# An LSTM stage's four passes in one program, with their inputs prepared two steps ahead

## What was changed

All four passes stand in one block. A pass is an object with its own semaphores, all of which are allocated at once. `xs` has two slots for each u, and the high and low parts are made for the step two further on, across the border of two passes as well. There are two sets of split weights; the next pass's raw weights are fetched by a transfer during the pass before, and GpSimd splits them into the set that is not in use. The turns of passes 1 and 3 are unrolled by two, and the first and last turns of every pass stand outside the loop. ScalarE's table of functions is loaded ahead of the first weight split, which is now one instruction instead of two.

```diff
-        xs = [[take(W, dt=F32R) for _ in range(2)] for _ in range(2)]
+        xs = [[[take(W, dt=F32R) for _ in range(2)] for _ in range(2)] for _ in range(2)]
-        ws = take(2, 2, 4 * D, dt=F32R)
+        ws = [take(2, 2, 4 * D, dt=F32R) for _ in range(2)]
-        for p in range(1, SKIPS + 1):
-            renew_semaphores()
-            with nc.Block() as block:
...
+            def two_on(self, it, j, c):
+                if c is not None and c + 2 >= self.count:
+                    after = phases[self.index + 1] if self.index + 1 < len(phases) else None
+                    k = c + 2 - self.count
+                    return after, k // after.p if after else 0, k % after.p if after else 0
+                return self, it + (j + 2) // self.p, (j + 2) % self.p
...
+            def over_items(self, eng, body):
+                def some(first, at):
+                    for turn in range(self.unrolled):
+                        for j in range(self.p):
+                            for u in range(2):
+                                c = None if at is None else (at + turn) * self.p + j
+                                body(first + turn, j, u, self.slot(turn, j), c)
+                blocks = self.turns // self.unrolled
+                some(0, 0)
+                with eng.Fori(1, blocks - 1) as it:
+                    some(it * self.unrolled, None)
+                some(self.turns - self.unrolled, self.turns - self.unrolled)
...
+        renew_semaphores()
+        phases = [Phase(i, p) for i, p in enumerate(range(1, SKIPS + 1))]
+        with nc.Block() as block:
+            @block.sync
+            def _(sp):
+                for ph in phases[1:]:
+                    sp.wait_ge(phases[ph.index - 1].w_low, 1)
+                    sp.dma_start(w_raw, raw_weights(ph.p)).then_inc(ph.w_loaded, 16)
...
+                        if c == 0 and before:
+                            for k in before.active(before.p - 1):
+                                pe.wait_ge(before.ready[k].sem, before.ready[k].done(before.last_of_gate(k, u)))
+                        pe.wait_ge(ph.xs_low.sem, ph.xs_low.done(m))
...
+            @block.gpsimd
+            def _(pool):
+                for ph in phases[1:]:
+                    w = ws[ph.index % 2]
+                    if ph.index >= 2:
+                        two_back = phases[ph.index - 2]
+                        for u in range(2):
+                            pool.wait_ge(two_back.done[o_].sem, two_back.done[o_].done(two_back.last_of_gate(o_, u)))
+                    pool.wait_ge(ph.w_loaded, 16)
+                    nc.gpsimd.tensor_copy(w[:, 0], w_raw).then_inc(ph.w_high, 1)
+                    pool.wait_ge(ph.w_high, 1)
+                    nc.gpsimd.tensor_tensor(w[:, 1], w_raw, w[:, 0].bitcast(F32), ALU.subtract).then_inc(ph.w_low, 1)
...
-                        if more and p > 1:
-                            high(*following(it, j), u)
+                        of, of_it, of_j = ph.two_on(it, j, c)
+                        if of and of.p > 1:
+                            high(of, of_it, of_j, u, slot)
...
-                        if more:
-                            if p == 1:
-                                dve.wait_ge(done[o_].sem, done[o_].done(m))
-                            low(*following(it, j), u)
+                        of, of_it, of_j = ph.two_on(it, j, c)
+                        if of:
+                            if of.p == 1:
+                                dve.wait_ge(ph.done[o_].sem, ph.done[o_].done(m))
+                            low(of, of_it, of_j, u, slot)
```

More of the change, by code:

```diff
@@ L1218, in build, with raw_weights @@
         take = carve()
-        lstm_sb = take(LSTM_COLS)
-        at = SKIPS * 8 * D
-        bih, bhh = lstm_sb[:, at:at + 4 * SKIPS], lstm_sb[:, at + 4 * SKIPS:at + 8 * SKIPS]
+        w_raw = take(2, 4 * D)
+        lstm_biases = take(8 * SKIPS)
+        bih, bhh = lstm_biases[:, 0:4 * SKIPS], lstm_biases[:, 4 * SKIPS:8 * SKIPS]
         bias_g = take(4 * SKIPS)
+        def raw_weights(p):
+            return lstm[:, 0:SKIPS * 8 * D].rearrange("p (t s c) -> p t s c", t=2, s=SKIPS)[:, :, p - 1, :]
         take = carve()
@@ L1255, in _ @@
             def _(sp):
-                sp.dma_start(lstm_sb, lstm).then_inc(s_lstm, 16)
+                sp.dma_start(lstm_biases, lstm[:, SKIPS * 8 * D:LSTM_COLS]).then_inc(s_lstm, 16)
+                sp.dma_start(w_raw, raw_weights(1)).then_inc(s_lstm, 16)
                 sp.wait_ge(fill_ready, 2)
@@ L1315, in _ @@
                 over_groups(dve, body, ahead=7)
-                dve.wait_ge(s_lstm, 16)
+                dve.wait_ge(s_lstm, 32)
                 nc.vector.tensor_tensor(bias_g, bih, bhh, ALU.add)
@@ L1381, in build @@
         gates = [[take(W) for _ in range(4)] for _ in range(2)]
-        unused = take(SKIPS)
+        unused = take(1)
         cell = [take(W) for _ in range(2)]
-        xs = [[take(W, dt=F32R) for _ in range(2)] for _ in range(2)]
+        xs = [[[take(W, dt=F32R) for _ in range(2)] for _ in range(2)] for _ in range(2)]
         hs = [[take(W, dt=F32R) for _ in range(2)] for _ in range(2)]
-        ws = take(2, 2, 4 * D, dt=F32R)
+        ws = [take(2, 2, 4 * D, dt=F32R) for _ in range(2)]
@@ L1387, in build @@
         i_, f_, g_, o_ = range(4)
-        for p in range(1, SKIPS + 1):
[L1389 to L1394, removed]
-                return (i_, g_, o_) if j == 0 else (i_, g_, f_, o_)
-            renew_semaphores()
-            with nc.Block() as block:
[L1401 to L1451, removed]
-                            for u in range(2):
-                                body(it, j, u, True)
-                    for j in range(p):
-                        for u in range(2):
[L1456 to L1488, removed]
-                        s.open(act)
[L1490 to L1506, removed]
-                        if more and p > 1:
-                            high(*following(it, j), u)
[L1509 to L1524, removed]
-                        s.open(dve)
[L1526 to L1532, removed]
-                        if p == 1:
-                            nc.vector.tensor_copy(by_batch(xs[u][0]), at_step(it, j, u)).then_inc(xs_high.sem, 1)
-                        dve.wait_ge(xs_high.sem, xs_high.done(item(it, j, u)))
-                        nc.vector.tensor_tensor(by_batch(xs[u][1]), at_step(it, j, u),
-                                                by_batch(xs[u][0]).bitcast(F32), ALU.subtract).then_inc(xs_low.sem, 1)
-                    def body(it, j, u, more):
-                        m = item(it, j, u)
-                        i, f, g = (flat(gates[u][k]) for k in range(3))
-                        c = flat(cell[u])
-                        dve.wait_ge(ready[i_].sem, ready[i_].done(m))
-                        dve.wait_ge(ready[g_].sem, ready[g_].done(m))
@@ new lines, in build, with __init__, active, item @@
+        class Phase:
+            def __init__(self, index, p):
+                self.index, self.p = index, p
+                self.nw = P // p
+                self.nbc = {1: 4, 2: 8, 3: 8, 4: 16}[p]
+                self.n = self.nbc * self.nw
+                self.turns = B // self.nbc // 2
+                self.unrolled = 2 if p % 2 else 1
+                self.count = self.turns * p
+                name = f"l{p}_"
+                self.w_high, self.w_low, self.w_loaded = (sem(name + k) for k in ("w_high", "w_low", "w_loaded"))
+                self.done = [steps(f"{name}done{k}", 2 * p) for k in range(4)]
+                self.ready = [steps(f"{name}ready{k}", 2 * p) for k in range(4)]
+                self.xs_high = steps(name + "xs_high", 2 * p)
+                self.xs_low = steps(name + "xs_low", 2 * p)
+                self.part_ready = steps(name + "part_ready", 2 * p)
+                self.cell_ready = steps(name + "cell_ready", 2 * p)
+                self.tcell_ready = steps(name + "tcell_ready", 2 * p)
+                self.hid_ready = steps(name + "hid_ready", 2 * p)
+                self.hs_high = steps(name + "hs_high", 2 * p)
+                self.hs_low = steps(name + "hs_low", 2 * p)
+            def active(self, j):
+                return (i_, g_, o_) if j == 0 else (i_, g_, f_, o_)
+            def item(self, it, j, u):
+                return it * (2 * self.p) + (2 * j + u)
+            def late(self, it, j, u):
+                return it * (2 * (self.p - 1)) + (2 * (j - 1) + u)
+            def early(self, it, j, u):
+                return it * (2 * (self.p - 1)) + (2 * j + u)
+            def of_gate(self, k, it, j, u):
+                return self.late(it, j, u) if k == f_ else self.item(it, j, u)
+            def last_of_gate(self, k, u):
+                return self.of_gate(k, self.turns - 1, self.p - 1, u)
+            def at_step(self, it, j, u):
+                return Y3[:, bass.ds((it * 2 + u) * self.nbc, self.nbc), j:j + (self.nw - 1) * self.p + 1:self.p]
+            def flat(self, t):
```

(175 more changed lines are left out.)

## The program it belongs to

```python
for p in range(1, MAX_SKIP + 1):                 # MAX_SKIP = 4
    nw = Tv // p
    wins = h[:, :nw * p, :].reshape(Bv * nw, p, Hd)
    last = _lstm_last(Wih[p - 1], Whh[p - 1], bih[p - 1], bhh[p - 1], wins)
    idx = jnp.arange(nw) * p + (p - 1)
    h = h.at[:, idx, :].set(last.reshape(Bv, nw, Hd))

# one step of _lstm_last, from h = c = 0:
g = x_t @ Wih.T + h @ Whh.T + bias
i, f, gg, o = jnp.split(g, 4, axis=-1)
c = jax.nn.sigmoid(f) * c + jax.nn.sigmoid(i) * jnp.tanh(gg)
h = jax.nn.sigmoid(o) * jnp.tanh(c)
```

## Baseline

| what | value |
|---|---|
| time, median of 3 runs | 2764.93 us (2757.38 to 2767.56) |
| the profiled execution's own time | 2757.9 us |
| its span | 2756.1 us |
| granted TensorE clock, mean of the span | 0.909 |
| busy, TensorE / VectorE / ScalarE / GpSimd | 83% / 77% / 62% / 33% |
| LSTM, 1068.6 to 1171.0 us (pass 1): TensorE, VectorE, ScalarE busy; clock | 71.92, 75.72, 79.13 us; 0.95 |
| 1171.0 to 1311.0 us (pass 2) | 126.43, 103.09, 109.22 us; 0.98 |
| 1311.0 to 1480.0 us (pass 3 and the start of 4) | 149.21, 137.59, 136.27 us; 0.96 |
| 1480.0 to 1640.0 us (pass 4) | 148.92, 133.75, 127.48 us; 0.99 |
| passes' first weight split on ScalarE (line 1492) | 1070.83, 1169.53, 1310.11, 1473.25 us |
| start of the stage behind it | 1638.65 us |

### Profiler output for the unedited kernel

The page is one execution under the profiler, slowest core; times in us unless marked ns, Lnnn a source line. Parts: engine busy times, 40 slices in busy tenths (PEclk is TensorE's granted clock), DMA queues, the critical chain, the costliest instruction groups (busy, mean ns, idle before and its releaser), DMA issues. The chain is left out here.

```text
span 2756.1 us, 49317 instructions
## 1 busy us (share of the span) xinstructions
PE 2276.0 (83%) x11724; PEld 1832.5 (66%) x11724; DVE 2135.8 (77%) x4629; ACT 1715.1 (62%) x2957; POOL 900.2 (33%) x792
## 2 busy tenths in 40 slices
PE   3997987599999898698898985736777799999970
PEld 2995964477777697577897763325655577777750
DVE  7665965588888787777787889766666699999968
ACT  1551333588888645877887862413333488888865
POOL 0000000477777400000000003027777456666650
PEclk7997998799999999999999985868888899999985
DMA  3000000344444492000000002001111122222229
GB/s 142 0 0 1 0 19 0 94 121 121 120 120 121 119 217 54 0 0 0 0 0 1 0 1 61 8 18 51 50 51 51 47 81 77 80 83 78 79 63 366
DMA packets 138030, 171.92 MB, mean 62 GB/s; under 512 B 16173, under 2 KB 93241, under 8 KB 136697
## 3 DMA queue, kind: packets, MB, share of 16 engines
q1 hardware_dynamic: 115960, 126.70, 16.9%
q0 software_dynamic: 17408, 36.21, 3.8%
q10 hardware_dynamic: 4608, 8.39, 0.8%
HBM read 105.63 MB, written 65.60 MB: 62 GB/s over the span
## 5 line engine op out<-in xcount | busy, mean ns | idle before, releaser
L253 PE MATMUL bank<-t 128*128 128x512 f32 (+1 forms) x2232 | 910.2, 408 | 104.1 <-DVE t L1536 70.1
L255 PE MATMUL bank<-t 128*128 128x512 f32 (+1 forms) x2232 | 867.4, 389 | 0.0
L254 PE MATMUL bank<-t 128*128 128x512 f32 (+1 forms) x2232 | 867.0, 388 | 0.0
L253 PEld LDWEIGHTS bank<-t 128*128 128x128 f32 x2232 | 432.5, 194 | 230.1 <-issue 76.3
L255 PEld LDWEIGHTS bank<-t 128*128 128x128 f32 x2232 | 430.2, 193 | 85.2
L254 PEld LDWEIGHTS bank<-t 128*128 128x128 f32 x2232 | 432.8, 194 | 66.1
L2107 POOL DMA_INDIRECT outs_scratch<-t x288 | 293.9, 1020 | 212.6 <-DMA outs_scratch<-t 106.4
L1503 ACT ACTIVATE t<-bank,t 128x512 f32<-128x512 f32 (+1 forms) x504 | 295.2, 639 | 89.2 <-PE bank L255 66.8
L1872 POOL DMA_INDIRECT rows_scratch<-t x256 | 259.3, 1013 | 187.2 <-DVE t L1909 106.4
L1158 POOL TENSOR_TENSOR t<-t 128x512 fp32r<-128x512 f32 x192 | 262.0, 1370 | 112.6 <-ACT t L1112 112.6
L1704 POOL CAST t<-t 128x1024 fp32r<-128x1024 f32 x9 | 9.4, 1043 | 743.6 <-DMA t<-ffn_dram 743.3
(11 more groups left out here) (256 smaller groups left out, 3920.6 us busy)
## 6 DMA issues: line engine op xcount, KB each, us to landing
t<-mask_scratch SPq DMA_DIRECT2D x192, 256.0 KB, 3.3
rows_scratch<-t SPq DMA_DIRECT2D x72, 264.0 KB, 6.4
t<-rows_scratch SPq DMA_DIRECT2D x72, 264.0 KB, 2.9
t<-outs_scratch SPq DMA_DIRECT2D x32, 512.0 KB, 10.4
X<-xT_dram SPq DMA_DIRECT2D x8, 1024.0 KB, 14.3
out_dram<-X ACTq DMA_DIRECT2D x32, 256.0 KB, 7.5
t<-ffn_dram SPq DMA_DIRECT2D x9, 512.0 KB, 3.5
outs_scratch<-t POOLq DMA_INDIRECT x288
```

The source lines that it names most:

```text
L253: nc.tensor.matmul(dst, w_low, x_high, start=start, stop=False)
L254: nc.tensor.matmul(dst, w_high, x_low, start=False, stop=False)
L255: return nc.tensor.matmul(dst, w_high, x_high, start=False, stop=stop)
```

## Expected

TensorE was taken to pace passes 2 to 4, ScalarE's wait for VectorE's multiply pass 1. Borders 24.5 plus steps inside 12 minus start 2 gave about 35 us off 2756 us: 2730 us, range 2712 to 2748.

## Timing with the edit

Run time went down by 1.4%.

The changed kernel took 2722.6 us (median of four runs, 2718.49 to 2725.19) where the kernel before took 2763.42 us (four runs, 2757.38 to 2767.56): a ratio of 0.9856, with a 95% interval of 0.9841 to 0.9871. Repeated on the chip of the experiments it took 2723.0 against 2764.07 us: 0.9855 (0.9839 to 0.9872). The stage is shorter by 32 us.

What follows compares the result with a forecast made beforehand.

Steps and rivals of the forecast that it cites:

- inputs two steps ahead: Inside passes 2 to 4, input parts made earlier shorten TensorE's waits: 6, 3 and 3 us kept, 12 us together.
- three borders: Between the four passes TensorE goes straight on: about 8 us saved a border, 24 to 25 us for three.
- start of the stage: About 2 us lost: table load ahead of the first weight split, and VectorE opening the semaphores of all passes.
- GpSimd's splits: Splitting the next pass's weights on GpSimd takes a few microseconds off the path, so it adds nothing to the sum.
- Pass 1 gains nothing inside: ScalarE's 1.04 us wait for VectorE's output multiply stays; removing TensorE's input waits, roughly a third of 70 us, brings nothing.
- Part of the gain in the turns goes back to the hidden state: Pass 2 keeps some 0.8 of 1.0 us a turn; passes 3 and 4 give back over half of 1.5 to 1.9.
- A border costs TensorE its stand and a slow restart: Between passes TensorE stands 7.20 us, then slow products cost some 2 us more; a stall of about 1 us stays.
- The strongest way to the other side: Denser TensorE granted 0.85 clock in passes 2 to 4, costing about 60 us, near 2790 us; slower by over 0.5%: 0.03.

## Afterwards

### Why the prediction was right in the time, and which terms were off

**The time.** Predicted were 2730 us, 35 us below the kernel before; measured were 2722.6 us, 41 us below (ratio 0.9856, 0.9841 to 0.9871). The LSTM stage itself went from 570.1 to 538.4 us, 31.7 us less where 34.5 had been summed up. The sum came so near by luck: its terms were off by 6.0, -3.8, -0.6 and -4.4 us, and these cancel.

**The main cause.** Two gains of about equal size, each shown by undoing it alone: inputs two steps ahead, and passes that follow without a barrier. With the inputs made one step ahead again, and still no barriers, the kernel took 2739.41 us and the stage 554.6 us: preparing inputs two steps ahead is worth 16.2 us. With the four blocks and their barriers back, and inputs still two steps ahead, it took 2741.67 us and the stage 552.1 us: going on without a stop from pass to pass is worth 13.7 us net. The 31.7 us divide as follows:

| term | predicted, us | measured, us | how measured |
|---|---|---|---|
| inputs two steps ahead | 12 | 18.0 | 570.1 - 552.1, added to four blocks |
| three borders | 24.5 | 20.7 | 13.7 net, with the next two terms added back (2.6 and 4.4) |
| start of the stage | -2 | -2.6 | 8.1 us to the first product, 5.6 with four blocks |
| GpSimd's splits | 0 | -4.4 | 538.4 - 534.0, splits of passes 3 and 4 cut to 8 columns |
| sum | 34.5 | 31.7 | 570.1 - 538.4 |

The kernel with four blocks and early inputs also keeps the unrolled turns and the weight split in one instruction, so the 18.0 us hold these too. By pass, from first product to first product, they are 8.0 us in pass 2, 4.7 in pass 3 and 3.4 in pass 4, where the prediction had 6, 3 and 3, and also 1.4 in pass 1 and 0.4 ahead of it, where it had nothing.

**Pass 1 gains nothing inside.** Right for its steady turns. It had been said that ScalarE's wait for the multiply that frees the gate tiles sets that pass, not TensorE's waits for inputs. A turn took 5.66 us before and after, and that wait stayed at 1.04 us. TensorE no longer waited for inputs there, but stood the same 1.3 us a turn until ScalarE had emptied a bank.

**Part of the gain in the turns goes back to the hidden state.** Right in kind, and the new waits close to what was counted. The prediction let the steps inside save 6, 3 and 3 us, so by its own numbers TensorE was to wait about 0.2 us a turn in pass 2 for the hidden state's low part, and about 1.1 and 1.2 us in passes 3 and 4; it waits 0.34, 1.15 and 1.27 us. What was mis-sized is the gain. By the stands in brackets a turn should be shorter by 0.66, 0.34 and 0.67 us (1.0, 1.49 and 1.94 us of old stands less the new ones), and it is shorter by 0.93, 0.64 and 0.93 us. The rows show why. The first two are from the kernel before, the last two from the changed one:

```profile
1225.04 0.39 PE L255 MATMUL bank<-t 128*128 128x512 f32 x1
1225.65 0.49 PE L253 MATMUL bank<-t 128*128 128x512 f32 x1 [0.22 <-DVE t L1536]
```

```profile
1223.17 0.39 PE L255 MATMUL bank<-t 128*128 128x512 f32 x1
1223.90 0.50 PE L253 MATMUL bank<-t 128*128 128x512 f32 x1 [0.34 <-DVE t L1614]
```

In an unbroken stretch a matmul of 512 columns starts every 0.23 us, but is drawn 0.39 us long, and a bracket counts from that modelled end. From start to start the stand of 0.22 us costs 0.61 - 0.23 = 0.38 us, 0.16 more than its bracket, and so does every other, also with 336 columns (drawn 0.32, started every 0.15). The product behind a stand costs another 0.1 us (0.79 us to the next one where the others take 0.68). Each turn has one stand less, so 0.26 us has to be added to the gain by brackets: 0.92, 0.60 and 0.93 us, within 0.04 us of what was measured. The unrolled loops have little part in it: with the same unrolling and inputs one step ahead the turns of pass 2 took 16.57 us, as before, those of pass 4 39.3; only pass 3's went from 19.54 to 19.4.

**A border costs TensorE its stand and a slow restart.** Right. What was mis-sized is its price: 8 us each was predicted, with about 1 us of stall left; 6.9 us is what the runs give (20.7 / 3). They are not alike. With four blocks put back, against the changed kernel with small splits, the last turn of a pass and the first of the next together took 5.7, 6.9 and 8.5 us more at the three borders (21.1 together; the difference of 0.4 us to 20.7 lies in other turns). At the first one the changed kernel still stands 2.8 us, until ScalarE has emptied a bank of pass 1, where about 1 us had been foreseen. Before the change TensorE stood 7.20 us at the border of passes 2 and 3, and the clock granted in the 4.3 us behind it was 0.50 of full speed, against 0.99 later. With four blocks put back the stand was 6.83 us and the clock 0.50 for 3.8 us. The Trainium skill ("TensorE: Matmul & The Clock Gate", in the part on what is actually happening) says that the clock is either full or half and falls after idling; the stretches at 0.50 and at 0.99 to 1.00 agree. The length of a stand did not decide it alone: behind the one of 2.8 us at the border of passes 1 and 2 the changed kernel had 1.00 in one execution and 0.50 in another.

**"GpSimd's splits take a few microseconds and lie off the path."** This step failed: a term put at nothing cost 4.4 us. GpSimd is off the path, but VectorE's operations stretch until GpSimd's are over. GpSimd is released to split pass 4's weights by the last product of pass 2, so it starts exactly at the border. In the two operations of 1.54 and 2.71 us VectorE got little more than one addition to a cell and one input part done, in 1.42 and 2.76 us instead of 0.69 and about 0.6, each ending about half a microsecond behind GpSimd's operation. The hidden state came late, TensorE stood 2.47 us, and the clock was 0.52 for the next 3.5 us. The first turn of pass 3 took 22.7 us; with GpSimd's splits cut to 8 columns it took 19.2 us, the stand was 1.19 us and the clock stayed at 1.00. That one border thus loses 3.5 of the 4.4 us. The split at the border of passes 1 and 2 slows VectorE as much (a multiply of 2.84 us instead of 0.69) but costs about 0.9 us: TensorE stands 2.8 us there with or without it. The one during the start of pass 1 was not undone. There VectorE took 1.26 us for a cast and 2.75 us for a subtraction instead of 0.42 and 0.69, and its first output multiply came 9.1 us behind the first product, against 8.3 with four blocks; that it cost some 0.8 us is an estimate from these two numbers. By it the splits would have cost 5.2 us, and the borders would be worth 21.5. The Trainium skill ("SBUF — State Buffer", on its two separate sides) says that VectorE with two inputs in SBUF and GpSimd reading SBUF take a pair of ports by an exclusive lock, so that one stands until the other's instruction is over; the trace agrees for the subtraction and the addition at the border of passes 2 and 3, with VectorE's ends at 1296.94 and 1299.62 us behind GpSimd's at 1296.38 and 1299.17.

**The strongest way to the other side did not come.** A denser TensorE was granted 1.00 of its clock in the bodies of passes 2 to 4, not the 0.85 feared (0.99 to 1.00 before), so the 60 us set against it were no loss at all.

**What stays open.** The stage accounts for 31.7 of the 41 us between the medians. On the chip of the experiments the rest of the kernel is 2194.0 us before and 2184.6 after, if the stage's traced length is taken from the median times. In single profiled executions, own time less stage, it is 2187.8 and 2191.8 us before, 2187.0 and 2182.1 in the changed kernel, and 2186.1, 2187.7 and 2190.2 in the three kernels of the experiments that alter it; so most of the 9 us is not told apart from what one execution differs from the next. One piece is steady. In the loop of copies and transposes directly behind the stage, whose code the change leaves alone, the groups of four products start 1.55 and 1.37 us apart in turn in both traces of the kernel before, and always 1.37 us apart in all five traces of the changed kernel and its variants. The first two rows are from before, the last two from after:

```profile
1648.01 1.12 PE L247 MATMUL bank<-small_sb,t 128*128 128x128 f32 x4 [0.26 <-DVE X L1617]
1649.56 1.11 PE L247 MATMUL bank<-small_sb,t 128*128 128x128 f32 x4 [0.43 <-DVE X L1617]
```

```profile
1615.33 1.12 PE L247 MATMUL bank<-small_sb,t 128*128 128x128 f32 x4 [0.26 <-DVE X L1679]
1616.70 1.12 PE L247 MATMUL bank<-small_sb,t 128*128 128x128 f32 x4 [0.26 <-DVE X L1679]
```

The first 120 products of this loop take 39.7 us instead of 42.3. Why is open, and so is where the remaining 6 to 7 us lie; no term of the sum held either. Without them the time would have been about 2732 us (2763.4 - 31.7), in the predicted range as well. In the medians undoing the early inputs costs 16.4 us, as in the stage (16.2); putting the blocks back costs 18.7 where the stage has 13.7, and these 5 us lie in the rest too.

### What to carry to other kernels

Where the pacing engine waits for operands that an engine with slack prepares, count what it will wait for next before crediting the whole wait: here the wait for the hidden state took back a third of it in pass 2 and two thirds to three quarters in passes 3 and 4 (0.34 of 1.0 us, 1.15 of 1.49, 1.27 of 1.94). Count a stand from start to start of the instructions, not by its bracket alone: a stand that goes away gave 0.26 us more here. A border of two blocks cost the stand, then a restart at half clock, some 7 us each here; with one block and the next pass's weights prepared ahead most of it went, also with inputs only one step ahead. Work given to GpSimd was not free while VectorE was near the path: look for the moment it is released, and keep it away from stretches in which VectorE feeds the pacing engine.

### What the runs showed of the hardware that had not been expected

- A VectorE operation that met one of GpSimd's splits lasted until that was over: 2.76 us for a 128x336 subtraction that takes about 0.6, beside GpSimd's 2.71 us over 128x1024. A cast was stretched as well, to 1.26 us from 0.42. It was seen in every kernel with the full splits, with one step ahead as well (1.41 and 2.70 us), and was gone with 8 columns.
- A stand of TensorE of 2.47 us was followed by half clock, one of 1.19 us at the same place with the small splits was not. Length alone did not decide it: at the border of passes 1 and 2 a stand of 2.79 us left the clock at 1.00 in one execution, and one of 2.82 us in another of the same kernel was followed by 4 us at 0.50. At the border of passes 2 and 3, 1.3 us more of waiting, with the restart behind it and VectorE's delay ahead of it, became 3.5 us of a turn.
- The start of the stage became longer: the first product came 8.1 us behind the start of the last evaluation where it came after 5.6 us with four blocks. The timelines show where: 1.28 us of table load and 0.20 us of the first small evaluation now stand ahead of the weight split, and VectorE, while it opens the semaphores of all passes, does no work for 1.13 us before its first input part, where with four blocks there is no such gap.
